# Expert inputs and activations turned by transposing DMAs of fp16 parts; y stored as two fp16 parts

**Profile.** The page is one execution under the profiler, slowest core; times in us unless marked ns, Lnnn a source line. Parts: engine busy times, 40 slices in busy tenths (PEclk is TensorE's granted clock), DMA queues, the critical chain, the costliest instruction groups (busy, mean ns, idle before and its releaser), DMA issues.

```text
span 1770.3 us, 26581 instructions
## 1 busy us (share of the span) xinstructions
PE 1681.1 (95%) x9268; PEld 868.9 (49%) x9268; DVE 968.5 (55%) x1910; ACT 537.9 (30%) x721; POOL 463.3 (26%) x424
## 2 busy tenths in 40 slices
PE   8999999999999999999999999999999899999970
PEld 4454444444455544455555554444445555545530
DVE  6656877866567743468784664434434433333325
ACT  4442332334345530033331224311111122222215
POOL 2211111148854447600000000012332122212213
PEclk9999999999999999999999999999999999999995
DMA  6210110144301024301123577655566587589336
GB/s 245 76 48 25 48 48 25 48 151 145 98 25 48 24 84 155 119 31 48 54 92 120 194 254 268 240 188 190 205 215 262 199 291 218 159 275 300 81 55 237
DMA packets 72352, 247.34 MB, mean 140 GB/s; under 512 B 11968, under 2 KB 12224, under 8 KB 72256
## 3 DMA queue, kind: packets, MB, share of 16 engines
q1 hardware_dynamic: 47920, 173.77, 27.3%
q0 software_dynamic: 24336, 72.29, 14.2%
HBM read 166.03 MB, written 79.99 MB: 139 GB/s over the span
## 4 chain that ended last, share of the span: by engine, by line
PE 78%; DVE 7%; POOL 6%; issue 3%; DMA 3%; ACT 2%; DVEq 0%; SPq 0%; ACTq 0%; POOLq 0%
PE ps L828 14%; PE ps L830 14%; PE ps L829 14%; PE ps L1085 5%; POOL bucket_rows L631 4%; PE ps L1237 3%; PE ps L1239 2%; PE ps L1238 2%; PE ps L838 2%; PE ps L1174 2%; PE ps L1173 2%; PE ps L1064 2%; PE ps L1069 2%; PE ps L1251 2%; PE ps L1252 2%
## 5 line engine op out<-in xcount | busy, mean ns | idle before, releaser
L828 PE MATMUL ps<-wslot,act_hi 128*128 128x512 f16 x1280 | 485.8, 380 | 2.5 <-DVE wslot L1578 1.5
L829 PE MATMUL ps<-wslot,act_hi 128*128 128x512 f16 x1280 | 485.7, 379 | 0.0
L830 PE MATMUL ps<-wslot,act_lo 128*128 128x512 f16 x1280 | 485.6, 379 | 0.0
L830 PEld LDWEIGHTS ps<-wslot,act_lo 128*128 128x128 f16 (+1 forms) x1280 | 125.3, 98 | 151.4 <-issue 0.6
L828 PEld LDWEIGHTS ps<-wslot,act_hi 128*128 128x128 f16 (+1 forms) x1280 | 125.3, 98 | 141.9 <-issue 1.8
L829 PEld LDWEIGHTS ps<-wslot,act_hi 128*128 128x128 f16 (+1 forms) x1280 | 125.3, 98 | 139.1 <-issue 0.5
L631 POOL DMA_INDIRECT bucket_rows<-pay,idx x157 | 173.7, 1106 | 46.3 <-issue 46.3
L624 POOL TENSOR_TENSOR nrm<-ssq,half_pow 128x8 f32<-128x8 f32 x40 | 77.1, 1928 | 236.8 <-DVE ssq L1826 236.5
L795 POOL DMA_INDIRECT sums<-yo,sum_i x27 | 42.9, 1589 | 257.6 <-DVE yo L2204 248.3
L1578 DVE SCALAR_TENSOR_TENSOR wslot<-stage,wslot 128x1024 f16<-128x1024 f32 (+1 forms) x72 | 84.8, 1219 | 11.8 <-ACT wslot L1299 11.7
L1299 ACT ACTIVATE wslot<-stage 128x1024 f32 (+1 forms) x72 | 71.9, 1045 | 52.2 <-PE ps L830 32.9
(11 more groups left out here) (331 smaller groups left out, 2765.4 us busy)
## 6 DMA issues: line engine op xcount, KB each, us to landing
stage<-in_weights SPq DMA_DIRECT2D x72, 512.0 KB, 4.2
expert_slots<-expert_w SPq DMA_DIRECT2D x8, 4096.0 KB, 18.6
z_prep_in<-in_weights SPq DMA_DIRECT2D x20, 512.0 KB, 4.9
expert_w<-z_prep_out SPq DMA_DIRECT2D x20, 512.0 KB, 3.0
f_prep_in<-in_weights SPq DMA_DIRECT2D x18, 512.0 KB, 9.3
expert_w<-f_prep_out SPq DMA_DIRECT2D x18, 512.0 KB, 5.4
agg_prep_in<-in_weights SPq DMA_DIRECT2D x16, 512.0 KB, 6.4
expert_w<-agg_prep_out SPq DMA_DIRECT2D x16, 512.0 KB, 5.8
```

The costliest lines, as they stand in the source:

```text
L828: pe.matmul(ps[:, b, :], lh, w_at(s, pos, 0, 0, 512), start=(pos == 0), stop=False)
L829: pe.matmul(ps[:, b, :], lh, w_at(s, pos, 1, 0, 512), start=False, stop=False)
L830: m = pe.matmul(ps[:, b, :], ll, w_at(s, pos, 0, 0, 512), start=False, stop=(pos == KC - 1))
```

**Timings so far.**

| what | value |
|---|---|
| time, median of 3 runs | 1770.26 us (1768.1 to 1772.47) |
| the profiled execution's own time | 1771.84 us |
| its span in the profile | 1770.3 us |
| mean granted TensorE clock, share of full | 0.981 |
| busy: TensorE / VectorE / ScalarE / GpSimd | 1681.1 / 968.5 / 537.9 / 463.3 us |
| DMA over the span | 247.34 MB, mean 140 GB/s |

**Task.**

```python
y = layernorm(x1)
topk_vals, topk_idx = top_k(y @ router_w.T + router_b, 2)
topk_w = softmax(topk_vals)
for e in range(8):
    cw = sum(where(topk_idx == e, topk_w, 0.0))
    h = gelu(y @ w1[e].T + b1[e])          # 1024 -> 512
    out = out + (h @ w2[e].T + b2[e]) * cw # 512 -> 1024
x = x1 + layernorm(out + y) * ln_w + ln_b
```

**Patch.** The row y is stored to DRAM as two fp16 parts side by side (high and low, 2 x 1024 numbers, as many bytes as before), which ScalarE and VectorE make in the stage that makes y. The gather brings the parts, and one transposing DMA, issued from ScalarE's queue, turns the 128 x 2048 numbers of a tile into the 16 blocks of the product's input. The gelu's result is split first (ScalarE, VectorE), and a second transposing DMA turns its 128 x 1024 numbers. TensorE does only the products: the second product of tile t now comes after the first product of t+2 (before: of t+1). At the start 44 filler matmuls stand where 24, a turn and 16 stood. The biases b1 and the x1 rows for the end move to other places in SBUF, and x1 is loaded in two parts.

```diff
-        y_rows = dram("y", [NP, D])
+        y_rows = nc.dram_tensor("y_parts", [NP, 2 * D], F16, kind="Internal").ap()
...
-        xg = w("xg", [P, 4, D])
-        xT_hi_t = w("xT_hi", [P, 2, KC, P], F16)
-        xT_lo_t = w("xT_lo", [P, 2, KC, P], F16)
+        xg = w("xg", [P, 4, 2 * D], F16)
+        xT = w("xT", [P, 2, 2 * KC, P], F16)
         g_in = w("g_in", [P, 2, FF])
         g32 = w("g32", [P, 2, FF])
-        gelu_hi = w("gelu_hi", [P, 2, 4, P], F16)
-        gelu_lo = w("gelu_lo", [P, 2, 4, P], F16)
+        g_parts = w("g_parts", [P, 2, 2, FF], F16)
+        gT = w("gT", [P, 2, 2 * FF // P, P], F16)
...
+            sp.wait_ge(S["f_g"], T)
             expert_made(0)
-            sp.wait_ge(S["x_T"], 2)
+            sp.wait_ge(S["x_in1"], turned_full(1))
...
+            def y_store(c, j):
+
+                pool.wait_ge(S["y_row_lo"], c + 1)
+                settle(pool)
+                pool.dma_start(y_d[:, ds(c, 1), :].rearrange("p a d -> p (a d)"),
+                               y_parts[:, j].rearrange("p a d -> p (a d)")).then_inc(S[f"rows_out{j}"], 16)
...
                 pool.wait_ge(S["f_y"], c + 1)
                 settle(pool)
-                for rows_d in (y_d, sum_d):
-                    pool.dma_start(rows_d[:, ds(c, 1), :].rearrange("p a d -> p (a d)"), yb[:, j, :])\
-                        .then_inc(S[f"rows_out{j}"], 16)
+                pool.dma_start(sum_d[:, ds(c, 1), :].rearrange("p a d -> p (a d)"), yb[:, j, :])\
+                    .then_inc(S[f"rows_out{j}"], 16)
...
             def gather(t):
 
                 if t > 3:
-                    pool.wait_ge(S["x_T"], t - 3)
+                    pool.wait_ge(S[f"x_in{t % 2}"], turned_full(t - 4))
...
-            def turn(t):
-
-                pe.wait_ge(S[f"xg_in{t % 4}"], 16 * (t // 4 + 1))
-                if t > 0:
-                    pe.wait_ge(S["xT_lo"], t)
-                transposes(1, xg[:, t % 4, :]).then_inc(S["x_T"], 1)
-
             def block_of(at, k, part, c0):
 
                 return expert_slots[:, ds(8 * at + k, 1), part, c0:c0 + 512].rearrange("p a d -> p (a d)")
@@ -1228,11 +1246,11 @@
             def first_product(t, at):
 
                 pe.wait_ge(S["w_made"], tile_value(pe, tile_u, t))
-                pe.wait_ge(S["xT_lo"], t + 1)
+                pe.wait_ge(S[f"x_in{t % 2}"], turned_full(t))
                 if t > 0:
                     pe.wait_ge(S["g_biased"], t)
                 for k in range(KC):
-                    xh, xl = xT_hi_t[:, t % 2, k, :], xT_lo_t[:, t % 2, k, :]
+                    xh, xl = xT[:, t % 2, k, :], xT[:, t % 2, KC + k, :]
                     wh, wl = (block_of(at, k // 2, part, (k % 2) * 512) for part in (0, 1))
...
-                pe.wait_ge(S["g_lo"], t + 1)
+                pe.wait_ge(S[f"gT_in{t % 2}"], 16 * (t // 2 + 1))
                 if t > 0:
                     pe.wait_ge(S["y_evac"], t)
                 for k in range(4):
-                    gh, gl = gelu_hi[:, t % 2, k, :], gelu_lo[:, t % 2, k, :]
+                    gh, gl = gT[:, t % 2, k, :], gT[:, t % 2, 4 + k, :]
...
-            def turn_gelu(t):
-
-                pe.wait_ge(S["g_gelu"], t + 1)
-                if t > 0:
-                    pe.wait_ge(S["g_lo"], t)
-                for k in range(4):
-                    m = pe.matmul(ps[:, 5, k * P:(k + 1) * P], g32[:, t % 2, k * P:(k + 1) * P], ident[:],
-                                  start=True, stop=True, is_transpose=True)
-                m.then_inc(S["g_T"], 1)
-
-            keep_busy(24, idle_w, idle_x)
-            turn(0)
-            keep_busy(16, idle_w, idle_x)
+            keep_busy(44, idle_w, idle_x)
             pe.wait_ge(S["experts_made"], 1)
             at = [tile_value(pe, tile_p, 0)]
             for t in range(MOE_TILES):
                 first_product(t, at[t])
                 if t + 1 < MOE_TILES:
-                    turn(t + 1)
                     at.append(tile_value(pe, tile_p, t + 1))
-                if t == 1:
-                    turn_gelu(0)
-                if t > 0:
-                    second_product(t - 1, at[t - 1])
-                    turn_gelu(t)
-            second_product(MOE_TILES - 1, at[-1])
+                if t > 1:
+                    second_product(t - 2, at[t - 2])
+            for t in (MOE_TILES - 2, MOE_TILES - 1):
+                second_product(t, at[t])
...
+                    act.activation(y_parts[:, 1 - j, 0, :], yb[:, 1 - j, :], ACT.Copy, scale=SX)\
+                        .then_inc(S["y_row_hi"], 1)
...
-            def turned(t):
-                act.wait_ge(S["x_T"], t + 1)
-                act.activation(xT_hi_t[:, t % 2], banks(1, 2).rearrange("p (k n) -> p k n", n=P), ACT.Copy, scale=SX)\
-                    .then_inc(S["xT_hi"], 1)
+            def turn(t):
+
+                act.wait_ge(S[f"xg_in{t % 4}"], 16 * (t // 4 + 1))
+                if t > 1:
+                    act.wait_ge(S["g_ready"], t - 1)
+                act.dma_start_transpose(out=xT[:, t % 2], in_=xg[:, t % 4, :]).then_inc(S[f"x_in{t % 2}"], 16)
+
+            def turn_gelu(t):
+
+                act.wait_ge(S["g_lo"], t + 1)
+                if t > 1:
+                    act.wait_ge(S["y_ready"], t - 1)
+                act.dma_start_transpose(out=gT[:, t % 2], in_=g_parts[:, t % 2].rearrange("p a d -> p (a d)"))\
+                    .then_inc(S[f"gT_in{t % 2}"], 16)
 
             def expert_tile(t):
-                if t + 1 < MOE_TILES:
-                    turned(t + 1)
                 act.wait_ge(S["g_biased"], t + 1)
                 act.activation(g32[:, t % 2, :], g_in[:, t % 2, :], ACT.Gelu).then_inc(S["g_gelu"], 1)
+                if t > 1:
+                    act.wait_ge(S[f"gT_in{t % 2}"], 16 * (t // 2))
+                act.wait_ge(S["g_gelu"], t + 1)
+                act.activation(g_parts[:, t % 2, 0, :], g32[:, t % 2, :], ACT.Copy, scale=SX).then_inc(S["g_hi"], 1)
                 at = tile_value(act, tile_p, t)
                 if t > 1:
                     act.wait_ge(S["y_evac"], t - 1)
                 act.activation(b2_cw[:, t % 2, :], b2s[:, ds(at, 1), :].rearrange("p a d -> p (a d)"), ACT.Copy,
                                scale=cw_slot[:, t:t + 1]).then_inc(S["b2_weighed"], 1)
-                act.wait_ge(S["g_T"], t + 1)
-                act.activation(gelu_hi[:, t % 2].rearrange("p k n -> p (k n)"), ps[:, 5, :], ACT.Copy, scale=SX)\
-                    .then_inc(S["g_hi"], 1)
-
-            turned(0)
+                turn_gelu(t)
+                if t + 2 < MOE_TILES:
+                    turn(t + 2)
+
+            act.wait_ge(S["x_in0"], 48)
+            act.wait_ge(S["x_in1"], 48)
+            turn(0)
+            turn(1)
             act.wait_ge(S["experts_made"], 1)
...
+            def y_row(c, j):
+
+                dve.wait_ge(S["y_row_hi"], c + 1)
+                settle(dve)
+                dve.scalar_tensor_tensor(y_parts[:, j, 1, :], yb[:, j, :], SX, y_parts[:, j, 0, :], ALU.mult,
+                                         ALU.subtract).then_inc(S["y_row_lo"], 1)
...
+            y_row(T - 1, 1)
...
-            def turned(t):
-                dve.wait_ge(S["xT_hi"], t + 1)
-                dve.scalar_tensor_tensor(xT_lo_t[:, t % 2], banks(1, 2).rearrange("p (k n) -> p k n", n=P), SX,
-                                         xT_hi_t[:, t % 2], ALU.mult, ALU.subtract).then_inc(S["xT_lo"], 1)
-
             def weighted(t):
 
                 dve.wait_ge(S["y_ready"], t + 1)
@@ -2212,23 +2237,22 @@
                 dve.scalar_tensor_tensor(g_in[:, t % 2, :], ps[:, 0, :], 1.0 / (SW * SX),
                                          b1s[:, ds(at, 1), :].rearrange("p a d -> p (a d)"), ALU.mult, ALU.add)\
                     .then_inc(S["g_biased"], 1)
-                if t + 1 < MOE_TILES:
-                    turned(t + 1)
-                if t > 0:
-                    weighted(t - 1)
+                if t > 1:
+                    dve.wait_ge(S[f"gT_in{t % 2}"], 16 * (t // 2))
                 dve.wait_ge(S["g_hi"], t + 1)
-                dve.scalar_tensor_tensor(gelu_lo[:, t % 2].rearrange("p k n -> p (k n)"), ps[:, 5, :], SX,
-                                         gelu_hi[:, t % 2].rearrange("p k n -> p (k n)"), ALU.mult, ALU.subtract)\
-                    .then_inc(S["g_lo"], 1)
-
-            turned(0)
+                dve.scalar_tensor_tensor(g_parts[:, t % 2, 1, :], g32[:, t % 2, :], SX, g_parts[:, t % 2, 0, :],
+                                         ALU.mult, ALU.subtract).then_inc(S["g_lo"], 1)
+                if t > 1:
+                    weighted(t - 2)
+
             dve.wait_ge(S["experts_made"], 1)
             for t in range(MOE_TILES):
                 expert_tile(t)
+            weighted(MOE_TILES - 2)
             weighted(MOE_TILES - 1)
```

More of the change, by code:

```diff
@@ L125, in program @@
         acc = put("acc", [P, T, D], F32, r1)
-        x1in = put("x1in", [P, T, D], F32, r2)
         adj = put("adj", [P, T, NP], F16, r_adj)
```

(42 more changed lines are left out.)

**Predicted.** TensorE was taken to set the expert stage's pace, with the DMA nearly full; 38 us saved, less 8 at the start and 13 to DMA, made it 17 us faster: 1753 us, range 1730 to 1800.

**Effect.** The kernel now needs 8.4% more time.

The changed kernel takes 1919.14 us (median of 4 runs, 1915.04 to 1926.14) against 1771.37 us: 1.0837 of the time before (95% interval 1.0813 to 1.0861), 148 us slower. The forecast was 17 us faster.

The account below looks back on a forecast made before the run.

Parts of the forecast that it names:

- what the transposes add to the DMA time: Expert stage: 21.2 MB of transposing DMA, at rates between 228 and 374 GB/s, needs 57 to 93 us more.
- sum of 275 to 311 us of DMA time: Expert stage: the 218 us of queues already there plus the new transposes, against a matmul floor of 280 us.
- A loss of 13 us: Expert stage: part of TensorE's gain lost to a nearly full DMA while a 4 MB expert load is in flight.
- the 38 us saved: Expert stage: twelve TensorE transposes a tile, about 1.4 us, leave the path of 27 tiles if their replacement stays hidden.
- The start: Start of the expert stage: some 8 us lost, as the third product waits for a transpose issued after the first activation.
- The extra passes over y: ScalarE and VectorE, making y: the added passes hide under the final node products, with no time priced.
- The way to the other side: Expert stage: transposing DMA at half the software queue's rate, 186 us; stage 404, kernel near 1850; slower had chance 0.32.

**Why the prediction was wrong.**

**The main cause.** The kernel became 148 us slower because the transposing DMAs, beside the other DMAs of the expert stage, run much slower than was priced: they land late, and meanwhile their issue holds ScalarE's queue. They move 21 MB in packets of 251 bytes. In two us with no other queue at work they moved 273 GB/s, beside gathers and adds 52 GB/s, beside a weight load 15 GB/s. The time with DMA packets in flight rose from 242 to 378 us, in a stage that took 324 us before. With the weight loads of five experts left out the changed kernel took 1877.9 us instead of 1919.1. With four buffers for the turned input instead of two, and each input transpose issued a tile earlier, it took 1867.5 us; packets were then in flight for all but 38 of 420 us, and the issues of transposes on ScalarE's queue made up 70% of the chain of work that ended last, from 1410 to 1700 us. With the input transposes of that kernel halved, and everything else left, it took 1807.8 us. That the slow transposes are the cause is shown. How much of it they cost as time of the DMA engines and how much as time of ScalarE's queue is not, as halving them shortened both.

**The step that failed: what the transposes add to the DMA time.** The prediction took the rates of the two queues that were there, 374 and 228 GB/s, as bounds, and so gave the 21.2 MB 57 to 93 us. By the time of their packets they took 155 us, 136 GB/s. Those queues moved packets of nearly 4 KB, and nothing in the profile before had packets of 251 bytes in this stage. Alone the transposes did run between the two rates, at 273 GB/s; what failed is that they would keep such a rate beside gathers, adds and loads, whose own packet time rose too, from 218 to 243 us. The prediction's sum of 275 to 311 us of DMA time should have been 398. The Trainium skill, "Advanced Engine Details and Errata", X-Bar Transpose (TRN2), expects transposing DMAs to be about as fast as regular ones, 350 to 400 GB/s. The trace differs, 273 GB/s alone and 136 GB/s over the stage against 361 GB/s for the load queue there, and the measurement decides.

**A loss of 13 us stood where some 180 came.** The prediction saw that the pair of transposes must land within about one tile's 10.4 us, and put the misses at 13 us without a working. From 324 us, less the 38 us saved, the stage went to 467. An input transpose landed after 14.1 us at the median, and a tile without any load took 14.5 us instead of 12.0. While a weight load was in flight the queues passed 1325 load packets and 1181 transposing ones in 20 us, so the transposes got 15 GB/s and their issue held ScalarE's queue, with the gelu behind it, for up to 20 us. That such an issue can hold the queue was no part of the prediction. The five loads are worth 41 us; they are the smaller part.

**What was right, and small.** TensorE's transposes are removable: with only the gelu turned by DMA an undisturbed tile took 11.23 us instead of 11.67. But that kernel took 1819.8 us, as its transposes meet the loads and the late second product frees a weight slot a tile later; without five loads it took 1774.4 us, no gain even then, as the load of x1 still cost a tile some 10 us of the 12 that 27 such tiles gain. The start cost about what was forecast: the first product came 4.1 us later and the third waited 6.7 us. The extra passes over y did hide: the first input transpose was issued at 1389.5 us, when the kernel before began to turn its first tile on TensorE.

**The way to the other side** that the prediction named, with 0.32 for all ways of being slower, was a transposing DMA at half the software queue's rate, 186 us of engine time, and the DMA setting the stage at 404 us, 1850 us in all. The direction and the culprit were right. That its 404 lies near the summed packet time of 398 us is luck: the transposes took 155 us, not 186, and the other queues 243, not 218. And the stage took 467 us, as the DMA did not set it alone: no packet was in flight for 97 of 475 us. Earlier issue cut that to 38 of 420 and gave 52 us back.

**Left open.** A kernel that issues the transposes from a queue with no compute behind it was not run. In the gelu part, the meeting with loads and the later weight slot were not divided. Nor was it measured by itself how much of the loss TensorE's lower clock adds. Thirteen matmuls after a wait came 0.425 us apart instead of 0.216, 2.7 us a wait; but the clock rose from 0.82 to 0.95 when only transposed bytes were taken away, so it follows the waits.

**What to carry to other kernels.**

Work moved from a full engine to the DMA must be priced with a rate for its own packets and in the company that they will meet: here 273 GB/s alone became 52 beside gathers and adds. A sum of packet times, such as the DMA share of a profile, can pass 100%, so it does not say how long the engines were taken. A DMA of short packets should not be on the path while a DMA of long packets is in flight: measure its landing during the load, not its median. Look at what else stands in the queue that issues it. Deferring a consumer by one tile also defers every buffer that it frees.

**What was not expected of the hardware.**

The packet time of a transposing DMA is not fixed: 29 to 31 ns in the changed kernel and in both kernels with four buffers and whole transposes, 24 ns with the input transposes halved. Two queues shared the engines by packets, not by bytes (1325 to 1181 beside a load). And the issue of a transposing DMA can hold ScalarE's queue, so that ScalarE's compute behind it stops too: in the changed kernel 1.25 to 1.6 us for a gelu transpose, 3.1 to 6.2 us for an input transpose right behind it with no load in flight, and up to 20.3 us beside a load.
